# A decoder layer on one core: weight loads in another order, first and last steps laid out anew, shared rows stored into the odd sum

## Chip, cores and metric

The kernel runs on 1 core of one Trainium2 chip. The metric is the device time of the program in microseconds (us), the median of the runs.

## What is computed

One post-norm decoder layer on 16 sequences of 128 tokens and 256 channels, float32:

```python
x = layernorm(x + attn(x, W_qkv, W_o))                  # 16 heads of 16, rotary, rms-normalised q and k, causal
x = layernorm(x + xattn(x, ctx, seg_id, W_kvc, W_dq, W_uq, W_qr, W_uk, W_kr, W_uv, W_o))
                                                        # 16 heads; latent keys/values, window of 8 positions per query
x = layernorm(x + ffn(x, gate_w, w_gate, w_up, w_down, sw_gate, sw_up, sw_down))

# ffn: 16 experts, 4 of them per token, at most 128 tokens each, plus a shared expert
scores = softmax(x @ gate_w.T); topk_w, topk_i = top_k(scores, 4); topk_w /= topk_w.sum(-1) + 1e-20
xg   = xpad[buf]                                        # tokens of each expert, in order, 128 slots
eout = (silu(xg @ w_gate) * (xg @ w_up)) @ w_down * weight_of_slot
y    = zeros.at[buf].add(eout)
shared = (silu(x @ sw_gate) * (x @ sw_up)) @ sw_down    # 352 wide, padded to 384
return y + shared
```

## The kernel before

A tile is one sequence of 128 tokens. Each of the 16 tiles goes through steps: **a** self-attention (project queries and keys, project values, rotary on VectorE, root on GpSimd (POOL), transposes, scores, exponentials, causal mask, values, output, norm), **b** cross-attention (input transposes, latent projections, queries, scores, softmax, values, output, norm), **c** routing (transpose, router product, top 4, rank of each token at its expert, four indirect stores of the row with its weights into `slots_dram`). Then **f**, the shared expert, in 4 units of 512 tokens (products k = 0 to 11, output rows j = 0 to 15), **d**, the 16 experts, and **e**, the sum and last norm in 8 groups of two tiles.

Tiles are pipelined: a Fori loop of 11 turns (i = 5 to 15) holds one step of tiles i, i-1, i-2, i-3 and i-4 each. What comes before and after it is written out call by call, one list for each engine: the order of the calls in a list is the order in that engine's queue, and semaphores join the lists. An engine that waits holds everything behind it.

SyncE's queue (SP) issues nearly all loads and stores. Its list begins with `load_xT(0)` and `wqkv`, then `wo`, the key weights (`uqT`, `ukT`), the latent weights, `load_seg(0)`, `load_x(0)` and `load_rest()`. That last one issues the value weights (`uvT`, `wox` in two halves), `wgate`, `wsh`, `wshd`, waits for the last column of `empty_row`, and stores `empty_row` over 16 blocks of `slots_dram` and the pad of both sums. Only then comes `load_xT(1)`.

The value weights lie in tiles that serve later for other things (`prob_bT`, `ew`, `ewd`); `multiply_wqk()` and `multiply_wvo(n)` fold weight pairs together on TensorE (PE) at the start.

The experts' results are added into two sums in memory, `y_dram[0]` (even experts) and `y_dram[1]` (odd experts), by indirect adding stores, `d_scatter(e)`, each of which waits for the one two before it. `store_rows(t)` first writes the tile's own rows into the even sum and zeros into the odd one. The shared expert's rows stay in SBUF (`y_shared`) and are added by VectorE at the end:

```python
            for g in range(FG):
                eng.wait_ge(y0_in[g], 16)
                if g == 0:
                    eng.wait_ge(f_y, TILES)
                fin = fin_in[0][g]
                eng.tensor_tensor(fin, fin, y_shared[g], ALU.add).then_inc(e_sum, 1)
```

SP fetches the even sum in 8 pieces once all `f_out` are done and the last even scatter has landed, then the odd sum in 8 pieces.

Lines of the profile: L579 transposes, L584 `a_project`, L589 `a_project_v`, L614 `a_scores`, L650 `a_out`, L707 `b_scores`, L736 `b_out`, L766 and L775 shared products, L784 `f_out`, L811 `d_project`, L819 `multiply_wqk`, L833 `multiply_wvo`, L1211 `a_square`, L1641 `a_scale`, L2059 the roots, L2039 the odd sum's add, L2137 `d_scatter`; on SP L378 `load_xT`, L399 `wox` second half, L405 and L408 `empty_row` and the zeros, L455 `swap_latents`, L569 the fetch of the sums.

Of the kernel before, what the change touches and what calls it, by code (L numbers as in the profile page):

```python
# [55 lines left out]
F_UNITS = NTOK // F_TOK  # L56
FJ = 2
# [3 lines left out]
def layer(nc, io, y_out):  # L61
    ctx = ExitStack()
    with ctx:
# [147 lines left out]
        fin_in = (cut((score_b, prob_b)), cut((x2T_all,)))  # L211
        y_shared = [t[:, :] for t in (qk_cos, qk_sin, qk_rot, qk_sq)] + cut((prob_a,))
# [160 lines left out]
        def _(eng):  # L373
# [12 lines left out]
            load(wo, "woT", wo_in)  # L386
            eng.dma_start(uqT, io["uqT"].rearrange("(h d) q -> d h q", d=XHD)).then_inc(wqk_in, 16)
            eng.dma_start(ukT, io["ukT"].rearrange("(h d) q -> d h q", d=XHD)).then_inc(wqk_in, 16)
            load(wkvc2, "wkvc2", wlatent_in)
            load(wdq, "wdq", wlatent_in)  # L390
            eng.dma_start(wkr2[:, :, :], io["wkr2"].rearrange("p (a n) -> p a n", a=2)).then_inc(wlatent_in, 16)
            eng.dma_start(wqr[:, :, :], io["wqr"].rearrange("p (a n) -> p a n", a=2)).then_inc(wlatent_in, 16)

            def load_rest():

                eng.dma_start(uvT, io["uvT"].rearrange("(h d) q -> d h q", d=XHD)).then_inc(wvo_in, 16)
# [3 lines left out]
                load(wgate, "wgateT", wffn_in)  # L400
# [3 lines left out]
                eng.wait_ge(pool_zeros, 1)  # L404
                eng.dma_start(empty_row[:, ROWW - 1:ROWW].bitcast(I32), io["empty_no"]).then_inc(empty_in, 16)  # L405
# [3 lines left out]
                for y in y_dram:  # L409
                    eng.dma_start(y[NTOK:NTOK + P, :], empty_row[:, 0:CM]).then_inc(zeros_out, 16)  # L410
# [51 lines left out]
            def store_rows(t):  # L462
# [1827 lines left out]
```

## Time and profile before

| | |
|---|---|
| median of 3 runs | 603.78 us (602.85 to 607.87) |
| the profiled execution | 605.7 us, span 604.0 us |
| PE busy | 522.4 us (86%) |
| VectorE (DVE) busy | 389.5 us (64%) |
| GpSimd (POOL) busy | 323.2 us (54%) |
| ScalarE (ACT) busy | 308.8 us (51%) |
| DMA | 45.83 MB, mean 76 GB/s |

The span runs from the first to the last instruction that the profiler saw; the profiled execution's own time is 1.7 us longer. Busy shares are means over stages that have different limits, so the stages are to be read one by one.

### The profile page before, as it was taken

Reading aid. Unit: us, or ns where it says so; the run is one execution under the profiler, and the core shown is the slowest. Engines: PE = TensorE matmul, PEld = TensorE weight load, DVE = VectorE, ACT = ScalarE, POOL = GpSimd, SP = SyncE. Lnnn points to the kernel's source line nnn. Section 1 sums busy time; section 2 is a strip of 40 time slices with the busy share of each in tenths; the row PEclk is TensorE's granted clock in tenths of the full one; section 3 lists DMA queues with packets and bytes.
Section 4 is the critical chain, followed back from the end, with each engine's and each line's share of the span. In section 5 each row is a group of like instructions: output and inputs, shape, how many; then the busy total and the mean of one; then the engine's idle time right before and its main releaser. Section 6 shows DMA issues by size and latency. Waiting matters only on the chain.

```text
span 604.0 us, 16522 instructions
## 1 busy us (share of the span) xinstructions
PE 522.4 (86%) x5456; PEld 400.5 (66%) x5456; DVE 389.5 (64%) x1469; ACT 308.8 (51%) x1011; POOL 323.2 (54%) x390
## 2 busy tenths in 40 slices
PE   3308889999999999999999999999989999999700
PEld 1304668787888778887788878887775655766500
DVE  2001486889779797797977979777657353344283
ACT  1003456858558585585764857658544422332214
POOL 2305537668668586685766857665142311254534
PEclk9558999999999999999999999999989999999955
DMA  9980101111111110111101101012033105478583
GB/s 262 266 183 10 32 3 33 47 59 49 55 56 46 56 48 30 52 30 30 48 20 46 34 23 48 21 29 57 2 105 113 39 17 155 93 171 199 69 278 122
DMA packets 61602, 45.83 MB, mean 76 GB/s; under 512 B 16630, under 2 KB 60162, under 8 KB 61568
## 3 DMA queue, kind: packets, MB, share of 16 engines
q1 hardware_dynamic: 54752, 40.20, 23.1%
q0 software_dynamic: 5376, 4.36, 4.0%
q10 hardware_dynamic: 1440, 0.84, 0.5%
q8 instruction: 18, 0.29, 0.2%
q14 instruction: 16, 0.13, 0.1%
HBM read 29.08 MB, written 19.83 MB: 81 GB/s over the span
## 4 chain that ended last, share of the span: by engine, by line
PE 76%; SPq 7%; DMA 6%; ACT 3%; DVE 3%; issue 2%; POOL 2%; ACTq 0%; POOLq 0%; DVEq 0%
PE bank L579 11%; PE bank L707 10%; PE bank L736 8%; PE bank L725 5%; PE bank L690 4%; PE bank L584 4%; PE bank L684 4%; PE bank L766 3%; PE bank L775 3%; PE bank L784 3%; PE bank L614 3%; PE bank L625 3%; PE bank L650 2%; PE bank L798 2%; PE bank L589 2%
## 5 line engine op out<-in xcount | busy, mean ns | idle before, releaser
L1280 ACT ACTIVATE prob_b<-score_b,negmax_b 128x128 f32<-128x128 f32 x256 | 99.3, 396 | 85.8 <-DVE negmax_b L1712 85.8
L2119 POOL DMA_INDIRECT slots_dram<-row,slot_no x64 | 64.6, 1009 | 83.2 <-DVE slot_no L1787 50.4
L2059 POOL TENSOR_TENSOR qk_rs<-qk_ms,minus_half 128x16 f32<-128x16 f32 x32 | 95.8, 2994 | 2.7
L1712 DVE CUSTOM_DVE_ANT_0 score_b<-bank,mask_b 128x128 f32<-128x128 f32 x256 | 56.7, 286 | 31.4 <-PE bank L707 30.9
L584 PE MATMUL bank<-wqkv,xT 128*128 128x512 f32 x64 | 34.1, 659 | 31.6 <-DMA xT<-in_xT 24.5
L736 PE MATMUL bank<-wvo,att_bT 128*128 128x256 f32 x256 | 59.5, 384 | 0.0
L2097 POOL TENSOR_SCALAR_AFFINE_SELECT prob_a<-prob_a 128x512 f32<-128x512 f32 x64 | 45.2, 738 | 13.7 <-ACT prob_a L1242 13.7
L736 PEld LDWEIGHTS bank<-wvo,att_bT 128*128 128x128 f32 x256 | 47.4, 190 | 7.4
L1280 ACT ACTIVATION_READ_ACCUMULATOR prob_b<-score_b,negmax_b 128x1 f32 x256 | 49.9, 195 | 0.0
L2137 POOL DMA_INDIRECT y_dram<-e_out,ex x16 | 24.8, 1552 | 44.9 <-issue 18.6
L1722 DVE TENSOR_TENSOR prob_b<-prob_b,rec_b 128x512 f32<-128x512 f32 x64 | 46.1, 720 | 2.2
L1287 ACT ACTIVATE prob_bT<-bank 128x512 f32<-128x512 f32 x64 | 36.8, 600 | 9.5 <-PE bank L579 7.9
L707 PE MATMUL bank<-k_rot,q_rot 32*128 32x128 f32 x1024 | 41.1, 275 | 0.0
L584 PEld LDWEIGHTS bank<-wqkv,xT 128*128 128x128 f32 x64 | 11.9, 207 | 41.0 <-issue 33.8
L579 PE MATMUL bank<-ident,prob_b 128*128 128x128 f32 x256 | 35.5, 276 | 0.9 <-ACT prob_a L1242 0.5
L707 PEld LDWEIGHTS bank<-k_rot,q_rot 32*128 32x128 f32 x1024 | 35.8, 191 | 0.0
L725 PE MATMUL bank<-prob_bT,v_b 128*64 128x512 f32 x128 | 34.1, 616 | 0.0
L684 PE MATMUL bank<-qcT,wqk 96*128 96x128 f32 x256 | 34.0, 276 | 0.0
L1242 ACT ACTIVATE prob_a<-bank 128x512 f32<-128x512 f32 x64 | 33.1, 619 | 1.3 <-PE bank L614 1.3
L690 PE MATMUL bank<-qcT,wqr 96*128 96x128 f32 x256 | 31.8, 275 | 0.0
L2056 POOL TENSOR_SCALAR qk_ms<-qk_ss 128x16 f32<-128x16 f32 x32 | 6.7, 210 | 46.1 <-DVE qk_ss L1623 43.7
L684 PEld LDWEIGHTS bank<-qcT,wqk 96*128 96x128 f32 x256 | 31.1, 192 | 0.4 <-issue 0.2
(175 smaller groups left out, 1250.6 us busy)
## 6 DMA issues: line engine op xcount, KB each, us to landing
ew<-in_ew SPq DMA_DIRECT2D x12, 352.0 KB
y_dram<-ex SPq DMA_DIRECT2D x18, 128.0 KB, 1.8
slots_dram<-ex SPq DMA_DIRECT2D x16, 136.5 KB, 3.6
ex<-slots_dram SPq DMA_DIRECT2D x16, 136.5 KB, 3.3
ewd<-in_ewd SPq DMA_DIRECT2D x12, 176.0 KB
xT<-in_xT SPq DMA_DIRECT2D x16, 128.0 KB, 2.1
x_in<-in_x SPq DMA_DIRECT2D x16, 128.0 KB, 2.1
ctxT<-in_ctxT SPq DMA_DIRECT2D x16, 128.0 KB, 2.2
```

What stands on the lines that cost most here:

```text
L579: return eng.transpose(out, in_, ident[0:in_.shape[0], 0:in_.shape[0]])
L584: mm = eng.matmul(bk_qk[:, :], xT[:, c, :], wqkv[:, c, 0:2 * CM], start=c == 0, stop=c == CC - 1)
L684: mm = eng.matmul(bk_ql[half][:, P * j:P * j + P], wqk[:, pair], qcT[:, :], start=True, stop=True)
L690: mm = eng.matmul(bk_qx[part][:, P * j:P * j + P], wqr[:, part, P * j:P * j + P], qcT[:, :], start=True, stop=True)
L707: mm = eng.matmul(bk_sb[j][:, P * i:P * i + P], query, key, start=part == 0, stop=part == 3)
L725: mm = eng.matmul(bk_bv[half][KVC * odd:KVC * odd + KVC, :].rearrange("p (j q) -> p j q", q=P), v_b[:, :], heads, start=True, stop=True)
L736: mm = eng.matmul(bk_bo[:, 0:CM], att_bT[:, 4 * half + i, :], wvo[:, 2 * i + half, :], start=half == 0 and i == 0, stop=half == 1 and i == 3)
L1280: ins = eng.activation(prob_b[:, h, :], score_b[:, h, :], ACT.Exp, bias=negmax_b[:, h:h + 1], scale=-1.0, accum_out=den_b[:, h:h + 1])
L1712: ins = eng.tensor_tensor_reduce(score_b[:, h, :], bk_sb[g][:, P * j:P * j + P], mask_b[:, :], -SCALE_B, 3.0e38, ALU.add, ALU.min, negmax_ ...
L1722: eng.tensor_tensor(prob_b[:, heads, :], prob_b[:, heads, :], rec_b[:, heads, None].to_broadcast([P, 4, P]), ALU.mult).then_inc(b_weights, 1)
L2059: eng.tensor_tensor(out, eps_tile, minus_half[:, 0:n], ALU.pow).then_inc(done_s, 1)
L2119: eng.indirect_dma_start(out=slots_dram[:, :], out_offset=bass.IndirectOffsetOnAxis(ap=slot_no[:, k:k + 1], axis=0), in_=row[:, :], in_off ...
```

## The change

The loop bodies of all engines stay as they are; what lies before and after them is laid out anew.

- SP's weight loads are taken apart into `load_out_weights()`, `load_key_weights()`, `load_latent_weights()` (which now has `wgate`), `load_value_weights()`, `load_shared()` and `store_zeros()`, and stand in another order among the tile loads. The four-byte column of `empty_row` is loaded from ScalarE's queue.
- PE, ScalarE, VectorE and POOL get new orders before and after the loop. ScalarE runs one early Exp on a spare column. `b_window(0)` stands first on POOL.
- The PSUM banks of steps f and d are dealt out anew.
- The shared rows of the first 12 tiles (F_STORED) are stored by `store_shared(j)` into `y_dram[1]` as its first contents, where zeros were stored before; zeros go only to tiles 12 to 15 and the pad. `d_scatter(1)` waits for the 12 stores. VectorE adds `y_shared` only for groups 6 and 7.

```diff
-        bk_fg = [bank[6], bank[5]]
+        bk_fg = [bank[2], bank[6]]
         bk_fu = [bank[4], bank[7]]
-        bk_fd = [bank[1], bank[2]]
-        bk_dx = [bank[3], bank[2]]
-        bk_dg = [bank[0], bank[4]]
-        bk_dm = [bank[3], bank[7]]
-        bk_do = [bank[1], bank[7]]
+        bk_fd = [bank[7], bank[1]]
+        bk_dx = [bank[3], bank[5]]
+        bk_dg = [bank[2], bank[4]]
+        bk_dm = [bank[0], bank[0]]
+        bk_do = [bank[7], bank[1]]
...
+            def store_zeros():
+
                 eng.wait_ge(empty_in, 16)
                 for e in range(E):
                     eng.dma_start(slots_dram[e * CAP:(e + 1) * CAP, :], empty_row).then_inc(zeros_out, 16)
-                for y in y_dram:
-                    eng.dma_start(y[NTOK:NTOK + P, :], empty_row[:, 0:CM]).then_inc(zeros_out, 16)
+                for t in range(F_STORED, TILES + 1):
+                    eng.dma_start(y_dram[1][t * P:t * P + P, :], empty_row[:, 0:CM]).then_inc(zeros_out, 16)
+                eng.dma_start(y_dram[0][NTOK:NTOK + P, :], empty_row[:, 0:CM]).then_inc(zeros_out, 16)
...
                 if e < EX_RING:
                     eng.wait_ge(c_sent, 16 * TOPK * TILES)
-                    eng.wait_ge(y_out_s, 16 * TILES)
...
                 eng.dma_start(y_dram[0][bass.ds(t * P, P), :], row[:, 0:CM]).then_inc(row_out_s, 16)
-                eng.dma_start(y_dram[1][bass.ds(t * P, P), :], empty_row[:, 0:CM]).then_inc(y_out_s, 16)
+            def store_shared(j):
+
+                eng.wait_ge(f_y, j + 1)
+                eng.dma_start(y_dram[1][j * P:j * P + P, :], y_shared[j // FJ][:, CM * (j % FJ):CM * (j % FJ) + CM])\
+                   .then_inc(y_out_s, 16)
...
+            load_ctx(0)
             load_seg(0)
+            load_key_weights()
+            load_value_weights()
+            load_xT(1)
+            load_seg(1)
+            load_latent_weights()
+            load_out_weights()
+            load_xT(2)
             load_x(0)
-            load_rest()
-            load_xT(1)
-            load_ctx(0)
-            load_xT(2)
-            load_seg(1)
             load_ctx(1)
+            load_xT(3)
             load_x(1)
-            load_xT(3)
             swap_latents(0)
-            load_xT(4)
-            swap_latents(1)
+            store_zeros()
             load_x(2)
             load_ctx(2)
+            swap_latents(1)
+            load_xT(4)
             load_seg(2)
+            load_shared()
+            store_rows(0)
+            swap_latents(2)
             load_x(3)
-            swap_latents(2)
             load_seg(3)
-            store_rows(0)
             keep_input(0)
             load_ctx(3)
```

PE before the first scores and on to the second step, and after the loop from the last self-attention values on:

```diff
             eng.wait_ge(wqk_sb, 2)
-            a_project(1)
             a_turn(0)
             multiply_wvo(0)
             eng.wait_ge(wvo_sb, 1)
             a_scores(0, 0)
             a_scores(0, 1)
             a_scores(0, 2)
             a_scores(0, 3)
-            a_project_v(1)
+            a_project(1)
             eng.wait_ge(a_exp, 4)
             multiply_wvo(1)
+            a_project_v(1)
+            multiply_wvo(2)
+            a_values(0)
+            a_turn_raw(0)
             eng.wait_ge(chain_a_rope, 3)
             a_project(2)
-            a_values(0)
-            a_turn_raw(0)
-            multiply_wvo(2)
...
+            eng.wait_ge(b_v, 15)
             b_out(13, 0)
+            a_turn_out(15)
             b_out(13, 1)
+            b_queries_latent(14, 1)
+            a_out(15)
+            b_scores(14)
+            b_input(15)
+            f_upper(0)
+            b_latent(15)
...
+            d_turn_mid(14)
+            d_gate_up(15)
             eng.wait_ge(d_out, 13)
+            d_project(14)
+            f_gate(11)
+            d_turn_mid(15)
+            f_upper(11)
+            d_project(15)
             f_out(12)
-            d_gate_up(15)
+            eng.wait_ge(d_out, 16)
             f_out(13)
-            d_turn_mid(15)
             eng.wait_ge(f_y, 13)
-            d_project(14)
-            d_project(15)
-            eng.wait_ge(d_out, 15)
             f_out(14)
```

SP after the loop (new order, beginning): `load_ctx(15)`, gate-up and down loads 0 and 1, `keep_input(12)`, `load_gate_up(2)`, `load_x(15)`, `load_seg(15)`, gate-up loads 3 to 5, `swap_latents(14)`, `load_down(2)`, `swap_latents(15)`, `store_rows(12)`. Before, `swap_latents(15)` stood behind `keep_input(13)` and `store_rows(12)`. Further on, `store_shared(8)` to `store_shared(11)` stand among `load_slots(4)` to `load_slots(6)`, behind `load_slots(0)`, and the last two behind `load_gate_up(8)`.

On the other engines:

```diff
+            eng.wait_ge(pool_zeros, 1)
+            eng.dma_start(empty_row[:, ROWW - 1:ROWW].bitcast(I32), io["empty_no"]).then_inc(empty_in, 16)
             eng.wait_ge(dve_setup, 4)
+            eng.activation(sh_act[:, 0:1], ones_bf[:, 0:1], ACT.Exp)
...
-            for g in range(FG):
+            for g in late_groups:
                 eng.wait_ge(y0_in[g], 16)
-                if g == 0:
-                    eng.wait_ge(f_y, TILES)
+                eng.wait_ge(f_y, FJ * (g + 1))
                 fin = fin_in[0][g]
                 eng.tensor_tensor(fin, fin, y_shared[g], ALU.add).then_inc(e_sum, 1)
             for g in range(FG):
+                eng.wait_ge(y0_in[g], 16)
                 eng.wait_ge(y1_in[g], 16)
-                eng.wait_ge(e_sum, g + 1)
+                if g == late_groups[0]:
+                    eng.wait_ge(e_sum, len(late_groups))
...
+                if e == 1:
+                    eng.wait_ge(y_out_s, 16 * F_STORED)
...
+            b_window(0)
             a_root(0, 0)
             a_root(0, 1)
+            a_causal(0)
             a_root(1, 0)
-            a_causal(0)
             a_root(1, 1)
-            b_window(0)
             a_norm_root(0)
+            a_root(2, 0)
             a_causal(1)
```

## Rows read from the trace of the kernel before

**Rows 1.** Page, part 2: PE's busy tenths in 40 slices of 15.1 us
```profile
PE   3308889999999999999999999999989999999700
```

**Rows 2.** Table of stretches: length, busy us by engine, PEclk, DMA share, GB/s
```profile
0.00:15.00 15.00, 5.37 (x8) 2.52 (x8) 3.56 (x10) 2.15 (x3) 3.11 (x8) 1.00 0.99 262
15.00:30.00 15.00, 4.84 (x32) 4.66 (x32) 1.38 (x2) 1.18 (x2) 5.27 (x3) 0.52 0.94 269
...
60.00:75.00 15.00, 12.12 (x133) 9.55 (x132) 7.06 (x16) 6.90 (x17) 8.83 (x13) 1.00 0.12 32
75.00:90.00 15.00, 13.45 (x213) 10.49 (x213) 12.80 (x52) 7.24 (x26) 5.60 (x7) 1.00 0.01 3
...
200.00:250.00 50.00, 50.00 (x628) 40.42 (x626) 41.63 (x169) 33.17 (x115) 35.51 (x42) 1.00 0.14 44
```

**Rows 3.** Timeline of PE up to the loop: start, duration, instruction, idle before
```profile
15.01 4.84 PE L819 MATMUL bank<-prob_b,score_b 128*96 128x64 f32 x32 [2.52 <-DVE qk_sin L1635]
...
44.35 3.75 PE L584 MATMUL bank<-wqkv,xT 128*128 128x512 f32 x4 [24.50 <-DMA xT<-in_xT]
...
51.53 1.17 PE L614 MATMUL bank<-qT,kT 32*128 32x128 f32 x32 [0.70 <-ACT wvo L1361]
...
65.55 0.95 PE L614 MATMUL bank<-qT,kT 32*128 32x128 f32 x24 [1.22 <-ACT qT L1222]
...
125.53 1.13 PE L650 MATMUL bank<-wo,att_aT 128*128 128x256 f32 x4
```

**Rows 4.** Timeline of SP's queue, first 50 us
```profile
16.71 1.02 SPq L399 DMA_DIRECT2D ewd<-in_wox  x1
...
23.29 1.03 SPq L405 DMA_DIRECT2D ex<-in_empty_no  x1
30.50 7.76 SPq L408 DMA_DIRECT2D slots_dram<-ex  x16
...
39.30 0.46 SPq L378 DMA_DIRECT2D xT<-in_xT  x1
```

**Rows 5.** Table of stretches, after the loop
```profile
430.00:445.00 15.00, 13.42 (x94) 10.72 (x92) 13.26 (x52) 10.75 (x43) 3.29 (x7) 1.00 0.14 43
445.00:460.00 15.00, 12.49 (x155) 9.80 (x152) 6.79 (x46) 4.35 (x18) 7.05 (x10) 0.89 0.35 97
```

**Rows 6.** Waits of PE from 395 us: total, times, longest
```profile
PE bank L707 <- DMA kk_swap<-x_kv: 2.5, 1, 2.5
```

**Rows 7.** Chain that ended last, 400 to 500 us: start, duration
```profile
424.88 3.83 PE bank L707 x128
...
448.07 5.48 PE bank L707 x128
```

**Rows 8.** Timeline of the last 50 us
```profile
566.65 2.75 PE L784 MATMUL bank<-wshd,sh_mid 128*128 128x256 f32 x12
...
567.31 1.55 POOL L2137 DMA_INDIRECT y_dram<-e_out,ex  x1 [2.30 <-DVE e_out L1819]
...
571.18 1.92 SPq L569 DMA_DIRECT2D score_b<-y_dram  x4
...
581.36 0.69 DVE L2039 TENSOR_TENSOR score_b<-score_b,x2T_all 128x512 f32<-128x512 f32 x1
```

**Rows 9.** DMA issues by line: size, us from issue to landing
```profile
ewd<-in_wox SPq DMA_DIRECT2D x1, 1024.0 KB, 10.7
```

**Rows 10.** Timeline of ScalarE, POOL and VectorE, first 30 us
```profile
10.98 1.28 ACT L1211 ACT_TABLE_LOAD   x1 [10.98 <-PE bank L584]
...
14.25 2.92 POOL L2059 TENSOR_TENSOR qk_rs<-qk_ms,minus_half 128x16 f32<-128x16 f32 x1
...
20.54 0.69 DVE L1641 TENSOR_TENSOR qk_pad<-qk_rot,qk_rs 128x512 f32<-128x512 f32 x1 [4.86 <-POOL qk_rs L2059]
```

**Rows 11.** Timeline of SP's queue, 50 to 140 us
```profile
70.81 2.52 SPq L455 DMA_DIRECT2D kk_swap<-x_kv  x4
91.81 0.37 SPq L378 DMA_DIRECT2D xT<-in_xT  x1
```

More of the change, by code:

```diff
@@ L56 @@
 F_UNITS = NTOK // F_TOK
+F_STORED = NTOK // P - F_TILES
 FJ = 2
@@ L498, in _ @@
                 store_rows(i - 4)
+            load_ctx(15)
+            load_gate_up(0)
+            load_gate_up(1)
+            load_down(0)
+            load_down(1)
             keep_input(12)
+            load_gate_up(2)
             load_x(15)
-            load_ctx(15)
-            swap_latents(14)
-            load_gate_up(0)
-            keep_input(13)
-            store_rows(12)
-            load_seg(15)
-            load_down(0)
-            load_gate_up(1)
-            swap_latents(15)
-            load_down(1)
-            load_gate_up(2)
-            store_rows(13)
+            load_seg(15)
             load_gate_up(3)
@@ L861, in _ @@
             a_turn(1)
+            eng.wait_ge(a_v, 2)
+            a_project_v(2)
             eng.wait_ge(a_res, 1)
@@ L868, in _ @@
             b_latent(0)
-            a_project_v(2)
-            b_queries_latent(0, 0)
             b_queries_rope(0, 0)
             b_queries_rope(0, 1)
+            b_queries_latent(0, 0)
             a_values(1)
+            eng.wait_ge(b_nope, 1)
+            b_queries_latent(0, 1)
             eng.wait_ge(b_rot, 2)
             a_turn_raw(1)
-            b_queries_latent(0, 1)
+            a_project(3)
             a_turn_out(1)
+            a_turn(2)
             a_out(1)
+            eng.wait_ge(a_kT, 3)
             b_scores(0)
-            eng.wait_ge(chain_a_rope, 5)
-            a_project(3)
             b_input(1)
-            eng.wait_ge(b_score, 2)
-            a_turn(2)
             multiply_wvo(3)
+            b_latent(1)
             eng.wait_ge(b_score, 3)
@@ L1098, in _ @@
             f_out(6)
+            c_ranks(15)
             eng.wait_ge(f_y, 6)
             f_out(7)
+            f_gate(6)
             f_gate(7)
+            eng.wait_ge(f_y, 7)
             f_upper(7)
@@ L1119, in _ @@
+            d_turn_mid(0)
+            f_out(11)
+            eng.wait_ge(f_y, 11)
             d_project(0)
-            eng.wait_ge(d_xT, 4)
-            f_out(9)
-            eng.wait_ge(d_out, 1)
-            f_out(10)
+            d_turn(3)
+            d_turn_mid(1)
+            d_gate_up(2)
             d_turn(4)
-            d_gate_up(2)
-            d_turn_mid(1)
+            d_project(1)
+            d_turn(5)
+            eng.wait_ge(d_xT, 5)
+            d_turn(6)
             d_gate_up(3)
-            d_turn(5)
@@ L1143, in _ @@
-            d_project(3)
-            d_turn_mid(4)
-            f_gate(10)
-            d_project(4)
-            d_turn_mid(5)
-            f_upper(10)
-            d_project(5)
-            d_turn(7)
-            d_gate_up(6)
-            d_turn(8)
+            d_turn_mid(4)
+            d_project(3)
+            eng.wait_ge(d_out, 3)
+            d_project(4)
+            d_gate_up(6)
+            d_turn_mid(5)
+            d_gate_up(7)
+            eng.wait_ge(d_out, 4)
+            d_project(5)
@@ L1153, in _ @@
+            eng.wait_ge(d_out, 5)
+            f_upper(9)
+            d_turn_mid(6)
+            f_gate(10)
+            eng.wait_ge(d_mid, 8)
+            f_upper(10)
+            d_turn(8)
+            eng.wait_ge(d_midT, 7)
+            d_turn_mid(7)
+            eng.wait_ge(f_mid, 10)
+            d_project(6)
+            d_project(7)
+            d_turn(9)
             eng.wait_ge(f_mid, 11)
-            d_gate_up(7)
-            eng.wait_ge(d_xT, 9)
-            d_turn_mid(6)
             d_gate_up(8)
-            d_turn_mid(7)
@@ L1159, in _ @@
-            d_project(6)
-            d_turn(9)
-            d_project(7)
             d_turn(10)
@@ L2165, in _ @@
             a_root(4, 1)
+            b_window(2)
             c_send(0)
```

577 lines of the change are left out of this document (291 added, 286 removed).

## The prediction

> **What bounds the kernel now.** I read the 40 slices of the page first. TensorE (PE) shows 9 tenths in nearly every slice from the seventh to the thirty-seventh, three to zero in the first three and none in the last two [rows 1]. The table of stretches gives the same in figures: in the loop PE is busy 50.00 of 50 us, and in the first 30 us 5.37 and 4.84 of 15 [rows 2]. So there are three stages with three limits: a start that waits, a body in which only PE work counts, and a tail without PE. I took each by its own view.
>
> Start: PE ends the products for the query-key weights at 19.85 and next works at 44.35, 24.50 us later, released by the load of xT for tile 1 [rows 3]. SP's timeline says why that load is late. It is issued at 39.30 behind every weight, behind a store queue that waits from 23.29 to 30.50 for the four-byte column of empty_row, and behind 16 zero stores that take 7.76 us to issue [rows 4]. The queues are full meanwhile: 262 and 269 GB/s over the first two stretches of 15 us [rows 2].
>
> From 65.55, where the scores of tile 1 start, to 125.53, where the loop's first product starts [rows 3], PE is busy nearly throughout; it is idle 2.88 and 1.55 us in the stretches 60 to 75 and 75 to 90 [rows 2].
>
> Body: 11 turns of the loop, unchanged by the diff but for one DMA less in store_rows(). No PE idle, so nothing to win or lose there.
>
> After the loop: PE is idle 1.58 and 2.51 us in the stretches 430 to 445 and 445 to 460 [rows 5]. The one long wait is 2.5 us for kk_swap [rows 6], and the cross-attention scores after it take 5.48 us against 3.83 for the ones before [rows 7].
>
> Tail: PE ends at 569.40; the first sum rows are fetched from 571.18; the first add of an odd sum row runs at 581.36, and the span ends at 604.0 [rows 8].
>
> **The change, part by part.** The sums run against the profiled execution, 605.7 us with a span of 604.0; it lies 1.9 us above the median of 603.78, and I apply the difference to the median.
>
> 1. Loads ahead of xT(1). Up to and with the value weights the new queue holds xT(0) 128, wqkv 768, ctxT 128, uqT 768, ukT 512, uvT 512 and wox 2048 KB: 4864 KB, or 4.98 MB, and 0.84 MB of constants on ScalarE's queue, 5.82 MB in all. At 262 GB/s for 15 us and 269 after [rows 2] that has passed at 15 + (5.82 - 3.93) / 0.269 = 22.0 us. In the old queue 6.77 MB stand up to the same point: by the same rate 25.6 us, while the second half of wox landed at 16.71 + 10.7 = 27.4 [rows 4, 9], 1.8 us later. So the value weights land at about 24 (bounds 22 and 27.4), and xT(1), 128 KB behind them, at 24 to 25.
>  The Trainium skill (DMA: Bandwidth & Descriptors, Specifications) puts the HBM limit of a core at about 358 GB/s; as an estimate from that figure the same bytes would have passed at some 16 us. The trace's 262 and 269 speak against it for these loads, and a scale that is ready only at 21.2 leaves little of it to gain.
>
> 2. First tile. qk_pad(0) is ready at 20.54 + 0.69 = 21.2 [rows 10]. b_window(0) now stands ahead of the two roots on POOL; its four instructions need some 3 us from the constants' landing at 11.0, so the roots start at 14.0 instead of 14.25: nothing. The early Exp takes the 1.28 us of the table load [rows 10] out of the first square: gain at best 1.3, spent on POOL behind b_window(0); I take nothing. a_turn(0) then runs at the low clock, 1.7 us, to 23 or 24. multiply_wvo(0) follows at 24.2: 1.08 us at the high clock, 2.2 at the low one, copy 0.6: scores of tile 0 at 27.0, before 51.53 [rows 3]: 24.5 us earlier.
>
> 3. Tile 0 to tile 1. Before, 51.53 to 65.55 = 14.0 us, but there a_project(1) was done already. Now: scores 2.0, a_project(1) at the low clock 3.75 [rows 3], square 0.6, sums 0.7, two roots of 0.2 + 2.9 [rows 10] 6.3, scale 0.7, turn 1.1, copies 1.1, hand-overs 0.3: 16.5. Scores of tile 1 at 43.5, 22.0 us earlier. PE's own work in it, some 13 us, fits beneath.
>
> 4. Tile 1 to the loop. 60.0 us before, with a_project_v(2) (1.1 us) and some 2.4 us of idle in it (the idle of 60 to 90 less what lies before 65.55). The first now runs earlier, a good half of the second is filled by a_project(3), a_turn(2) and b_latent(1) moved up: 57.5. The loop starts at 101.0, 24.5 us earlier.
>  What hides the zeros: 22 stores (16 slot blocks, 4 row blocks of the odd sum, a pad of each sum) at 7.76 / 16 = 0.49 us [rows 4] are 10.7 us of SP's time. They stand between swap_latents(0) and load_x(2), load_ctx(2), swap_latents(1), load_xT(4). In the old trace those places are 73.3 (70.81 + 2.52) and 91.81 [rows 11]: 18.5 us for 10.7 of stores, so they fit. If that gap shrank by more than 7.8 us, each us more would cost one. c_send(0), which waits for all 22, is over 30 us later. load_shared() lies beside the loop's first turns. store_rows(0) now stands ahead of swap_latents(2) and waits for ScalarE's c_row_copy(0), behind c_router_exp(0): about 2 us of slack before the loop's b_scores(2). Cost nothing, bounds 0 and 3.
>
> 5. After the loop. swap_latents(15) no longer stands behind keep_input(13) and store_rows(12), so the 2.5 us [rows 6] and the 5.48 - 3.83 = 1.65 us of slow scores [rows 7] can go: 4.2. Shared products (f_upper(0), f_gate(0)) move into the softmax gaps: of the 1.58 us [rows 5] perhaps 1. In front of swap_latents(14) stand now six gate-up loads (2.2 MB, 8 us at 269 GB/s); before, one. b_scores(14) comes 4.7 us later than before, behind b_out(13), and that covers them. Together 5 gained, bounds -2 (the swap late, or new waits in the changed bank order) and 7.6.
>
> 6. Rows of the odd sum. store_shared() writes 12 x 128 KB; 16 zero row stores go. On DVE six of the eight y_shared adds of 0.69 us go: 4.1 us of work, worth nothing, since the chain from 581.36 is released by the fetch of the odd sum, 10.2 us after the first fetch was issued [rows 8], and the old adds fitted into that time. d_scatter(1) and all POOL work behind it now wait for the twelfth row; f_out(11) runs ahead of d_project(0), so the row is down before e_out(1): nothing.
>
> 7. End. SP's fetch started 1.8 us after PE's end, held by the scatter issued at 567.31 [rows 8]. Now four f_out (1.3 us each) follow d_project(15), two more than before, so the scatters land within PE's own time and f_down opens the fetch at once: gain 1.7, bounds 1 and 2.6. From the fetch to the end, 32.8 us, nothing changes.
>
> Sum: 24.5 + 5 + 1.7 = 31.2. 603.8 - 31.2 = 572.6, forecast 573.
>
> **The rivals.**
> A. The start wins less: the value weights keep their 27.4 and the clock stays low. Two more matters decide: 3.4 us of landing, and PE's clock. The row at 44.35 shows four passes at 0.94 us each after the long idle [rows 3], twice the later time, and the stretch 15 to 30 has a granted clock of 0.52, that is 1.2 GHz for most of it [rows 2]. New idle pieces lie around a_turn(0), multiply_wvo(0) and the copy. If these held the clock at 1.2 GHz to the scores of tile 1, the 13 us of PE work there would take 26 and become the chain: 27 + 26 = 53 instead of 43.5, gain 15: 582. With the weights late alone, 576. The Trainium skill (TensorE: Matmul & The Clock Gate, Part 1) says that the low clock is the default and that activity releases it; the trace agrees with the 0.52 above.
> B. SP becomes the bound of the second step: the zeros, 10.7 us, push ctxT(2), swap(1) or xT(4) past their use. For: my steps are shorter than the old ones. Against: 7.8 us of slack. Price about 6: 579.
> C. The gap at the swaps stays or moves: part 5 gives 0 or -2: 578 to 580.
> D. Slower than before: d_scatter(1) waits for twelve rows whose stores stand on SP behind load_slots(0) (all sends) and load_gate_up(8) (the first expert's products), and each scatter, product result and slot load behind it stops. Up to a delay of some us the expert queue absorbs it; from there each us costs one. To end slower than before it must wait 31 us longer, to about the time when the eighth expert is due. Nothing in the trace asks for that.
> E. The load order does nothing because PE's first wait was only moved, to the value weights at 40 or later. It needs half the measured rate: scores of tile 0 at 42.8, 8.7 us earlier, and 6.7 from parts 5 and 7: 588.
>
> **How the numbers follow.** Forecast 0.60 (568 to 577), A 0.14, B 0.08, C 0.09, D 0.01, E 0.01; better than forecast, with all idle gone (gain 37), 0.07: 566. The range 566 to 583 takes in the bounds of parts 1 to 5 as far as they are likely together. About 1%, 6 us, is what a measurement here tells from no change. Faster by more: 0.97; within: 0.015; slower: 0.015.
>
> **What would show it.** PE's longest wait shrinks from 24.5 us to under 5; xT(1) lands at 24 to 25; scores of tile 0 at 27, of tile 1 at 43.5; first product of the loop at 101; steps of the loop still 25.06 us apart. No wait for kk_swap over 0.5 us after the loop; the fetch within 0.3 us of PE's end; 32 to 33 us from there to the end. Wrong would be: a PE wait between 45 and 95 (B), a scores group of over 5 us after the loop (C), or POOL idle before its second scatter (D).

## The result and the profile after

The changed kernel takes 572.82 us, median of 4 runs (571.31 to 576.22), against 603.54 (602.85 to 607.87) for the kernel before in the same session: ratio 0.948, 95% interval 0.942 to 0.954. The forecast was 573.0. The profiled execution took 573.95 us with a span of 572.2; its parts are compared with those of the 604.0 us span before.

Page, part 2, of the changed kernel: PE's busy tenths, one slice being 14.3 us. It answers to [rows 1]: of the three poor slices at the start (3, 3 and 0 tenths) one is left, and the end looks as it did.

```profile
PE   3899899999999999999999999999999999999600
```

Table of stretches of the changed kernel, with the columns of [rows 2]. The third line is the stretch from the scores of tile 1 to the loop, the last three answer to [rows 5].

```profile
0.00:15.00 15.00, 5.29 (x14) 2.96 (x14) 4.25 (x10) 2.08 (x3) 4.99 (x12) 0.96 1.00 247
15.00:30.00 15.00, 12.27 (x80) 9.31 (x80) 0.69 (x1) 5.00 (x10) 6.42 (x5) 0.50 0.80 215
42.42:102.49 60.07, 56.52 (x728) 45.44 (x728) 45.24 (x157) 38.01 (x121) 34.99 (x40) 1.00 0.36 93
200.00:250.00 50.00, 50.00 (x627) 40.33 (x626) 41.72 (x168) 33.21 (x115) 35.43 (x43) 1.00 0.12 33
405.00:420.00 15.00, 15.00 (x200) 12.24 (x200) 12.73 (x61) 9.35 (x40) 5.05 (x9) 1.00 0.05 14
420.00:435.00 15.00, 15.00 (x176) 9.81 (x175) 9.76 (x58) 7.51 (x27) 4.07 (x4) 1.00 0.02 3
435.00:450.00 15.00, 15.00 (x68) 10.82 (x67) 8.43 (x25) 8.18 (x29) 5.72 (x7) 1.00 0.26 77
```

From 15 to 30 us PE is now busy 12.27 us where it was busy 4.84, at a granted clock of 0.50, which is its 1.2 GHz. In the loop nothing changed. After the loop PE has no idle left in the 45 us where it had 1.58 and 2.51 in 30.

PE's timeline up to the second step (start, duration, instruction, idle before it and its releaser), against [rows 3]:

```profile
14.16 5.35 PE L856 MATMUL bank<-prob_b,score_b 128*96 128x64 f32 x32 [2.49 <-DMA prob_b<-in_ukT]
21.55 1.94 PE L610 MATMUL bank<-ident,qk_pad 128*128 128x128 f32 x8 [2.04 <-DVE qk_pad L1682]
23.42 1.98 PE L870 MATMUL bank<-prob_bT,ew 128*64 128x256 f32 x8
26.09 2.09 PE L645 MATMUL bank<-qT,kT 32*128 32x128 f32 x32 [0.70 <-ACT wvo L1399]
28.11 3.38 PE L615 MATMUL bank<-wqkv,xT 128*128 128x512 f32 x4
...
42.42 0.95 PE L645 MATMUL bank<-qT,kT 32*128 32x128 f32 x24
```

The wait of 24.50 us for xT(1) has disappeared: behind the wait for the first weights (wqkv), 7.22 us (7.12 before), the longest waits of the start are 2.49 and 2.04 us. Where the 31.8 us of the two spans lie:

| | before | after | gain | forecast |
|---|---|---|---|---|
| scores of tile 0 | 51.53 | 26.09 | 25.4 | 24.5 |
| from there to scores of tile 1 | 14.02 | 16.33 | -2.3 | -2.5 |
| from there to the loop | 59.98 | 60.07 | -0.1 | +2.5 |
| the loop, 11 turns | 275.77 | 275.70 | 0.1 | 0 |
| loop's end to PE's end | 168.10 | 161.31 | 6.8 | 5 |
| PE's end to the first fetch | 1.78 | 0.03 | 1.7 | 1.7 |
| fetch to the end | 32.82 | 32.67 | 0.2 | 0 |

SP's queue of the changed kernel in the first 100 us, the zeros and the issues on both sides of them, against [rows 4, 11]:

```profile
14.70 1.79 SPq L380 DMA_DIRECT2D xT<-in_xT  x1
...
45.96 3.42 SPq L464 DMA_DIRECT2D kk_swap<-x_kv  x4
49.42 8.04 SPq L417 DMA_DIRECT2D slots_dram<-ex  x16
57.51 3.44 SPq L419 DMA_DIRECT2D y_dram<-ex  x5
60.98 0.88 SPq L420 DMA_DIRECT2D y_dram<-ex  x1
61.91 0.83 SPq L458 DMA_DIRECT2D x_in<-in_x  x1
62.78 0.43 SPq L449 DMA_DIRECT2D ctxT<-in_ctxT  x1
63.26 3.39 SPq L464 DMA_DIRECT2D kk_swap<-x_kv  x4
66.69 0.58 SPq L380 DMA_DIRECT2D xT<-in_xT  x1
```

There is hardly a pause between 45.96 and 67.27. The product that needs this last load, xT(4), starts at 69.87.

Chain that ended last, the cross-attention scores after the loop; in [rows 7] the second group took 5.48 us, and ahead of it lay the wait of [rows 6]:

```profile
406.19 3.78 PE bank L738 x128
...
425.17 3.78 PE bank L738 x128
```

Timeline of the end (PE, POOL, SP, VectorE), against [rows 8]:

```profile
534.05 5.45 PE L821 MATMUL bank<-wshd,sh_mid 128*128 128x256 f32 x24 [0.69 <-DVE sh_mid L1841]
...
535.21 1.55 POOL L2181 DMA_INDIRECT y_dram<-e_out,ex  x1 [1.00 <-DVE e_out L1860]
...
539.53 0.89 SPq L600 DMA_DIRECT2D prob_b<-y_dram  x2
...
543.54 5.15 SPq L600 DMA_DIRECT2D x2T_all<-y_dram  x8
...
542.27 1.48 DVE L2073 TENSOR_TENSOR prob_b<-prob_b,prob_a 128x512 f32<-128x512 f32 x2 [7.88 <-DMA prob_b<-y_dram]
549.56 0.69 DVE L2081 TENSOR_TENSOR score_b<-score_b,x2T_all 128x512 f32<-128x512 f32 x1 [5.81 <-DMA x2T_all<-y_dram]
```

The last scatter is issued 4.3 us ahead of PE's end, so the fetch opens with it. Then VectorE stands 5.81 us for the first piece of the odd sum, whose load is issued 4.0 us after that of the first even piece.

### The profile page after: what moved, and what is told of

It is laid out like the page before. It is cut to its first block, busy times and chain, and to the rows that moved or that the text cites. A ratio compares the mean times of both kernels' runs of the same rounds, so it can differ in the third digit from the quotient of the medians.

```text
span 572.2 us, 16500 instructions
## 1 busy us (share of the span) xinstructions
PE 520.3 (91%) x5456; PEld 400.2 (70%) x5456; DVE 384.5 (67%) x1463; ACT 310.3 (54%) x1012; POOL 322.5 (56%) x390
## 3 DMA queue, kind: packets, MB, share of 16 engines
q1 hardware_dynamic: 54608, 40.20, 24.5%
## 4 chain that ended last, share of the span: by engine, by line
PE 85%; POOL 4%; DVE 3%; DMA 3%; issue 2%; ACT 1%; ACTq 1%; SPq 1%; POOLq 0%; DVEq 0%
PE bank L610 13%; PE bank L738 11%; PE bank L767 9%; PE bank L756 5%; PE bank L721 5%; PE bank L715 5%; PE bank L615 5%; PE bank L799 3%; PE bank L821 3%; PE bank L810 3%; PE bank L835 3%; PE bank L656 3%; PE bank L645 3%; PE bank L681 3%; PE bank L848 2%; PE bank L620 2%
## 5 line engine op out<-in xcount | busy, mean ns | idle before, releaser
L610 PEld LDWEIGHTS bank<-ident,prob_b 128*128 128x128 f32 x256 | 29.7, 145 | 3.4 <-DVE prob_b L1763 1.9
L721 PEld LDWEIGHTS bank<-qcT,wqr 96*128 96x128 f32 x256 | 29.8, 192 | 1.2 <-ACT qcT L1300 1.0
```

Of the source, the lines that this page charges most:

```text
L610: return eng.transpose(out, in_, ident[0:in_.shape[0], 0:in_.shape[0]])
L721: mm = eng.matmul(bk_qx[part][:, P * j:P * j + P], wqr[:, part, P * j:P * j + P], qcT[:, :], start=True, stop=True)
```

## The experiments

Each kernel is the changed one with the edit named; all compute the whole layer. Times are medians; ratios are to the kernel before on the same chip.

**New start, old end.** What stands after the loop on each engine, the banks of steps f and d, and the odd sum's first contents as before:

```diff
+            keep_input(12)
+            load_x(15)
             load_ctx(15)
+            swap_latents(14)
             load_gate_up(0)
+            keep_input(13)
+            store_rows(12)
+            load_seg(15)
+            load_down(0)
             load_gate_up(1)
-            load_down(0)
+            swap_latents(15)
             load_down(1)
-            keep_input(12)
...
-            swap_latents(14)
             load_down(2)
-            swap_latents(15)
-            store_rows(12)
-            store_shared(0)
...
```

> The new order up to the loop, the old one behind it (old banks of steps f and d, zeros stored by the row stores, all shared rows added at the end). Theory: the two ends add up. The start's gain in the two traces is 125.53 - 102.49 = 23.0 us, so 603.5 - 23.0 = 580.5; the wait for kk_swap (2.5 us) and the 5.5 us scores after it come back. Rival: what the start gains is partly given back after the loop, since the softmax gaps there are set by other engines: then it stands above 584.

Measured: 581.81 us, ratio 0.964 (0.960 to 0.968), 9.0 more than the changed kernel. The loop starts at 102.65 (102.49 in the changed kernel), PE ends at 545.11, the fetch opens 1.76 later. So start and end don't touch each other, and the end with its layout is worth 5.5 us up to PE's end and 1.7 from there to the fetch. Behind the fetch this trace is 1.0 us longer than the changed kernel's, but the kernel before, with the same end, took 32.82 us there, so that part is no gain of the edit. No run takes the end apart: what its banks, SP's order and the engines' orders give each stays open. The wait for kk_swap is back, in the waits of PE after the loop (total, times, longest):

```profile
PE bank L728 <- DMA kk_swap<-x_kv: 2.1, 1, 2.1
```

**Old start, new end.** All five engines' lists before the loop as before, SP's with them:

```diff
-            load_ctx(0)
-            load_seg(0)
+            load_out_weights()
             load_key_weights()
+            load_latent_weights()
+            load_seg(0)
+            load_x(0)
             load_value_weights()
+            load_shared()
+            store_zeros()
             load_xT(1)
-            load_seg(1)
-            load_latent_weights()
-            load_out_weights()
+            load_ctx(0)
             load_xT(2)
-            load_x(0)
+            load_seg(1)
...
```

> The old order up to the loop on all engines and in SP's queue, the new one behind it. One piece of the new start stays: the four-byte column of empty_row is loaded from ScalarE's queue, so SP does not wait 6.2 us for it in front of the zero stores; against that stand 22 zero stores instead of 18 (2 us). Theory: the new end gives 8.7 us (168.10 to 161.32 from the loop's end to PE's end, and 1.9 behind it) and the column some 4: 591. Rival, if the end's gain came from the start's earlier loads: 599.

Measured: 594.57 us, ratio 0.985 (0.982 to 0.988). The end's gain stays whole, but the loop starts at 122.98, 2.55 us earlier than before and not the 4 expected; PE's long wait is back at 21.79 us. Against the kernel before, this end alone gains 9.1 us and the start alone 21.9; both together gained 30.7.

**Only SP's start as before**, the other engines' new (the same diff as above, SP alone).

> The changed kernel with SP's old order before the loop alone: all weights and the zeros ahead of xT(1); the engines keep their new orders. Theory (the load order makes the start): SP reaches xT(1) at about 34, it lands at 38 to 39, a_project(1) runs then, and the scores of tile 1 come at 53 instead of 42.4: 11 us more, 584. Rival (the engines' new order hides the late tile): under 577.

Measured: 589.76 us, ratio 0.977 (0.974 to 0.981), 16.9 more than the changed kernel. PE's timeline:

```profile
27.11 1.94 PE L610 MATMUL bank<-ident,qk_pad 128*128 128x128 f32 x8 [10.05 <-DVE qk_pad L1682]
...
42.72 3.78 PE L615 MATMUL bank<-wqkv,xT 128*128 128x512 f32 x4 [10.10 <-DMA xT<-in_xT]
```

One wait has become two. The second is the load, issued at 36.29 behind the zeros. The first one I had not counted: POOL's new list begins with b_window(0), which waits for seg(0); the old queue issues that at 13.62 and it reaches POOL at 17.1, so the roots run 5.7 us late (19.96 in place of 14.25 [rows 10]).

**Only SP's start new**, the other engines' lists before the loop as before:

```diff
+            a_project(1)
             a_turn(0)
...
             a_scores(0, 3)
-            a_project(1)
+            a_project_v(1)
...
-            b_window(0)
             a_root(0, 0)
             a_root(0, 1)
-            a_causal(0)
             a_root(1, 0)
+            a_causal(0)
             a_root(1, 1)
+            b_window(0)
```

> The changed kernel with the old orders before the loop on TensorE, ScalarE, VectorE and POOL; SP's new order stays. Theory (both parts are needed, since SP's load of seg for tile 1 waits for b_window(0), which stands on POOL behind the roots and the causal mask of tile 1 here): xT(2) and the latent weights are issued only at about 43, a_project(2) waits, the scores of tile 1 come at 55 to 57, 586. Rival (SP's order alone does it): 575 or less.

Measured: 592.6 us, ratio 0.983 (0.980 to 0.987), 19.8 more than the changed kernel. The scores of tile 0 stand at 28.96, near the new place, and then

```profile
22.53 3.75 PE L615 MATMUL bank<-wqkv,xT 128*128 128x512 f32 x4 [5.71 <-DMA xT<-in_xT]
...
48.35 3.75 PE L615 MATMUL bank<-wqkv,xT 128*128 128x512 f32 x4 [14.94 <-DMA xT<-in_xT]
```

xT(2) is waited for 14.94 us. SP's queue shows nothing between 16.4 and 41.16, where load_seg(1) goes out:

```profile
14.56 1.77 SPq L380 DMA_DIRECT2D xT<-in_xT  x1
41.16 0.34 SPq L454 DMA_DIRECT2D seg<-in_seg  x1
```

load_seg(1) waits until b_window(0) has read seg(0). The old list has b_window(0) behind the roots of tile 1, and its last instruction on POOL ends at 41.13:

```profile
40.45 0.68 POOL L2123 TENSOR_SCALAR mask_b<-mask_b 128x128 f32<-128x128 f32 x1 [0.20 <-POOL mask_b L2121]
```

 Loops: 117.97 with SP's part undone, 120.64 with the others' undone, 122.98 with both, 102.49 with neither. Either half of the start alone gives back 2.3 or 5.0 us of 20.5: they are not two gains but one. (That SP's half gives 2.3 and the others' 5.0 depends on this pair of lists; it says nothing of either by itself.)

**The slack of the zeros.** The 16 zero blocks are stored, waited for, and stored again:

```diff
                 for e in range(E):
                     eng.dma_start(slots_dram[e * CAP:(e + 1) * CAP, :], empty_row).then_inc(zeros_out, 16)
+                eng.wait_ge(zeros_out, 16 * E)
+                for e in range(E):
+                    eng.dma_start(slots_dram[e * CAP:(e + 1) * CAP, :], empty_row).then_inc(zeros_out, 16)
```

> The changed kernel with the 16 slot blocks zeroed twice in the same place of SP's queue, the second time after the first has landed: some 8 us of issuing and 3 to 4 of waiting more, 11.5 in all. By the prediction the gap there had 7.8 us of slack, so the cost is 3.7 us: 576.5. Rival from the trace of the changed kernel: load_xT(4) is issued at 66.69 and its product runs at 69.87, so the slack is used up already and nearly all of it, 10 to 11 us, comes out: 583 to 584.

Measured: 585.73 us, ratio 0.969 (0.966 to 0.972), 12.9 more. xT(4) goes out at 77.83 and not at 66.69, and PE waits for it:

```profile
80.34 3.75 PE L618 MATMUL bank<-wqkv,xT 128*128 128x512 f32 x4 [9.08 <-DMA xT<-in_xT]
```

Of 11.1 us delay 9.1 are waited; the scores of tile 2 were 1.2 later than in the changed kernel anyway. That leaves a slack of some 0.8 us where the prediction had 7.8. The rest of the 12.9 us is mostly slower products: the 1.2 us were lost ahead of the wait, where a query product took 3.18 us and not 2.05, and the product behind the wait took 3.75 us and not 1.88, at a granted clock of 0.83 from 80 to 95 us.

**The zeros behind xT(4).**

```diff
-            store_zeros()
             load_x(2)
             load_ctx(2)
             swap_latents(1)
             load_xT(4)
+            store_zeros()
```

> The changed kernel with the stores of zeros moved behind load_xT(4) on SP (they stood ahead of load_x(2), load_ctx(2), swap_latents(1) and load_xT(4)); all else as in the changed kernel. The run with doubled zeros put the slack of load_xT(4) at about 0.8 us, so SP's order is nearly late there. In the changed kernel PE is idle 3.55 us of the 60.07 from scores(1) to the loop, and the waits that the trace names in it (1.25 on prob_b, 0.82 on qcT, 0.74 on qT) are for VectorE and ScalarE, not for a transfer. If the zeros cost nothing as they stand (prediction, part 4), the time is that of the changed kernel, 572.8 (571.5 to 574), and the interval stays 60 us plus or minus what the clock does. Rival: the zeros' place holds xT(4) up as the slack suggests and the interval falls by 1 to 3 us, to 570 to 572 in all. The slack of load_xT(4) grows from under 1 us to some 10.

Measured: 575.42 us (574.23 to 577.42), ratio 0.954 (0.952 to 0.956). No gain: no wait for a load appears on PE in either kernel between the scores of tile 1 and the loop, so a slack of 0.8 was enough. From the scores of tile 1 (41.87) to the loop (105.19) it takes 3.2 us more than in the changed kernel, while PE's waits named there are the same, and the granted clock was lower: 0.84 in the stretch 42 to 63, 1.00 in the changed kernel.

```profile
42.00:63.00 21.00, 19.74 (x263) 16.81 (x264) 11.13 (x23) 6.82 (x15) 11.28 (x14) 0.84 0.11 30
```

**The odd sum as before**: zeros in all its rows, no store_shared(), eight adds on VectorE.

```diff
-        early_groups, late_groups = list(range(F_STORED // FJ)), list(range(F_STORED // FJ, FG))
+        early_groups, late_groups = list(range(0)), list(range(FG))
...
+                eng.dma_start(y_dram[1][bass.ds(t * P, P), :], empty_row[:, 0:CM]).then_inc(y_out_s, 16)
```

> The changed kernel with the shared rows kept in SBUF and added by VectorE for all eight groups, zeros stored into the odd sum by the row stores, no wait of the second scatter for twelve rows; orders as in the changed kernel. Theory: the six adds saved (4.1 us) lay beside the fetch, so nothing: 573, with the first odd add still 10.2 us after the first fetch. Rival: the adds counted, 575 to 577; or the wait of the second scatter counted, 571 or less.

Measured: 575.84 us (575.57 to 575.98), ratio 0.954 (0.951 to 0.956), 3.0 above the changed kernel, but not where the edit lies. From the loop's start to PE's end it takes 436.85 us, against 437.01, and from the fetch 32.63 against 32.67. The trace is longer ahead of the loop (104.29 for 102.49), where this edit only takes four stores out of SP's queue: the query products at 47.16 and 50.13 took 3.17 and 1.61 us, in the changed kernel 2.05 and 1.06, and the granted clock from 42 to 50 us was 0.87 for 1.00. So in the stages that it touches the stored rows cost and bring nothing, as forecast.

**b_window(0) behind the first roots**, and load_seg(1) behind the latent and output weights:

```diff
-            load_seg(1)
             load_latent_weights()
             load_out_weights()
+            load_seg(1)
...
-            b_window(0)
             a_root(0, 0)
             a_root(0, 1)
+            b_window(0)
```

> The changed kernel with b_window(0) behind the two roots of tile 0 on POOL, and SP's load of seg for tile 1 behind the latent and output weights. Theory: the roots start at 12.3 instead of 14.0, qk_pad(0) is ready 1.5 us earlier, and the value weights (landed at 22.3) become the last: scores of tile 0 some 1.1 us earlier; the rest of the start is PE work, so up to 1.1 us of gain: 571.7. Rival: nothing, since POOL's two roots of tile 1 and the low clock set the next step anyway: 572.8.

Measured: 573.74 us (572.95 to 574.96), ratio 0.950 (0.947 to 0.953). The scores of tile 0 and tile 1 do come 1.1 and 1.2 us earlier (25.01, 41.22). From there the query products are slow once more, 3.18 and 1.60 us at a granted clock of 0.80 from 42 to 50 us, and the loop starts at 102.95. In time it can't be told from the changed kernel.

**Without the early Exp.**

```diff
-            eng.activation(sh_act[:, 0:1], ones_bf[:, 0:1], ACT.Exp)
```

> The changed kernel without the early Exp of one column that loads ScalarE's table ahead of its first work. Prediction, part 2: that edit is worth nothing, as ScalarE's first real activation waits for data anyway. The table load then stands ahead of the first activation after the table is needed: 1.3 us, of which nothing is seen as long as the product that it waits for is later. Expected 572.8 (571.5 to 574), scores(0) at 26.1 plus or minus 0.5. Rival: the load comes at the first Square or Exp on the path to scores(0), and that is 1.3 us later, 574.1.

Measured: 573.72 us (571.51 to 576.0), ratio 0.952 (0.949 to 0.954), and 572.0 us of span. The first square comes at 12.24 in place of 10.85, the scores of tile 0 at 26.34 in place of 26.09: 1.4 us on ScalarE end as 0.25 on PE, because POOL's window stands between: the first root starts at 14.65 in place of 14.40, behind a window that began 0.4 us later for its constants.

**Alternating fetches.** The pieces of the even and the odd sum by turns, and the two remaining y_shared adds directly ahead of their group:

```diff
-            for n, y_in in enumerate((y0_in, y1_in)):
+            for n in range(2):
                 eng.wait_ge(d_added[n], 16 * E // 2)
-                yv = y_dram[n][0:NTOK, :].rearrange(tokens, p=P, j=FJ)
-                for g in late_groups + early_groups if n == 0 else range(FG):
+            for g in range(FG):
+                for n, y_in in enumerate((y0_in, y1_in)):
+                    yv = y_dram[n][0:NTOK, :].rearrange(tokens, p=P, j=FJ)
```

> The changed kernel with the fetch of the two sums in turn, group by group, both waits ahead of it, groups 6 and 7 adding their shared rows in their own turn. Theory (the tail is set by the wait for the first piece of the odd sum, 10.0 us after the fetch begins, and then by VectorE's 1.66 us a group): the first pair is there after 4 to 5 us, the last pair after some 17 by the 276 GB/s of that slice; 4 us less, 569. Rival (the 4 MB of the fetch set the end, whatever the order): under 1 us of change.

Measured: 568.85 us (567.99 to 570.08), ratio 0.943 (0.940 to 0.945). The first odd add runs 3.5 us after the fetch has begun, not 10.0:

```profile
541.27 0.69 DVE L2080 TENSOR_TENSOR score_b<-score_b,x2T_all 128x512 f32<-128x512 f32 x1 [8.61 <-DMA x2T_all<-y_dram]
```

Not all of the 6.6 is kept. VectorE stands 0.99 us once more, and the two late adds now stand between the others, 1.3 us; from the fetch to the end it is 28.5 us against 32.7. The span is 5.9 us shorter: 4.2 from here, 2.2 from a clock that rose sooner in the start, where this kernel is the changed one word for word, less 0.5 between loop and PE's end.

**Fetches ahead of PE's end**: five pieces of the even sum as soon as the last even scatter has landed; SP no longer waits for f_down, only for the last use of x2T_all.

```diff
-            eng.wait_ge(f_down, TILES)
...
+            eng.wait_ge(d_added[0], 16 * E // 2)
+            for g in late_groups + early_groups[:3]:
+                fetch(0, g)
+            eng.wait_ge(d_added[1], 16 * E // 2)
+            eng.wait_ge(f_mid, 12)
+            for g in range(FG):
+                fetch(1, g)
+                if 3 <= g + 2 < FG - len(late_groups):
+                    fetch(0, g + 2)
```

> The changed kernel with the end laid out anew: the even sum (complete after the add of expert 14) is fetched for five groups before TensorE has ended, as its buffers are free by then; the rest of the fetches alternate between the odd and the even sum; SP waits for the last gate/up products (x2T_all is free then) and not for the last down product. In the changed kernel the fetch starts with the end of TensorE and the first odd add follows 10.0 us later, the last instruction 22.6 us after that; the run with alternating fetches (568.85) had 3.5 us to the first odd add, and 25.0 from there, for 0.99 us without data and the two adds of the shared rows (1.3) that then stood between the others. Here the last add of expert 15 is issued 4.3 us before TensorE's end and lands some 1 us before it, so the first odd group can be on its way 0.7 us before that end: first odd add about 2.5 to 3.5 us after TensorE's end, end 22.6 us after it, tail 25.1 to 26.1 in place of 32.7: 566 (565 to 567.5). Rival: the adds into the sums and the fetches share the queues and the first odd group lands no earlier than in the run with alternating fetches: tail 26.6 to 28.5, 567 to 569.

Measured: 569.4 us (568.73 to 570.41), ratio 0.944 (0.942 to 0.946). From PE's end to the last instruction it takes 26.5 us (28.5 with alternating fetches, 32.7 in the changed kernel), between the 26.1 of my expectation and the 26.6 of the rival. The median doesn't show it (569.4 for 568.85), nor do the spans (567.4 for 566.3): of the two profiled executions the loop of this one starts at 102.61 and that of the other at 100.25, and behind the loop PE takes 162.59 us where it took 161.31 in the changed kernel, with two waits for slots of experts (0.44 and 0.39 us) that stand ahead of the edit. In the chain that ended last, the last scatter takes 4.95 us from issue to the fetch that it releases, beside the fetches already under way; I had counted with some 3.3:

```profile
536.61 4.95 DMA y_dram<-e_out,ex
541.58 2.79 DMA x2T_all<-y_dram
```

**PE's first waits filled.** On the kernel above (`fetch_early`); products of ones, read by nobody, in three waits of the first tile:

```diff
+            def fill(n):
+                for _ in range(n):
+                    eng.matmul(bank[5][:, 0:P], ones_bf[:, :], ones_bf[:, :], start=True, stop=True)
+            eng.wait_ge(dve_setup, 4)
+            fill(32)
             eng.wait_ge(wqkv_in, 16)
             a_project(0)
             a_project_v(0)
+            fill(20)
             eng.wait_ge(chain_a_rope, 1)
             multiply_wqk()
+            fill(24)
```

> The kernel of fetch_early with products of ones that nobody reads (128x128 bf16, into a free bank) put into three waits of TensorE in the first tile: 32 ahead of a_project(0), 20 behind a_project_v(0), 24 behind multiply_wqk. The traces of the changed kernel and its variants show the granted clock at 0.50 from 15 to 26 us and 0.82 to 1.00 from 26 to 42; the same a_project(1) took 3.38 us in one and 1.98 in another, and the two products of queries around 47 us 3.1 us in most and 4.8 to 5.6 in three. If it is TensorE's idle time in the first 26 us that keeps the clock at its lower level, a_project(0) (3.59 us) and multiply_wqk (5.35) run at about half their time, scores(1) comes 14.3 us after scores(0) instead of 16.3, and no dip follows at 47 us: scores(0) 24 to 25.5 (the value weights land at 22.3 and hold it), the loop starts at 98 to 100 instead of 102.6, and the time is 565 to 567.5 against 569.4 of fetch_early. Rival: the low clock has nothing to do with the idle time, and the fills only take TensorE's time where they outlast the wait: each of them some 0.1 us, 569.4 to 571.

Measured: 570.8 us (568.11 to 573.99), ratio 0.946 (0.943 to 0.950): not faster than without. PE's timeline:

```profile
2.89 3.23 PE L884 MATMUL bank<-ones_bf 128*128 128x128 bf16 x32 [2.89 <-DVE ones_bf L1883]
7.00 1.99 PE L623 MATMUL bank<-wqkv,xT 128*128 128x512 f32 x4 [0.88 <-DMA wqkv<-in_wqkvT]
...
13.94 3.69 PE L864 MATMUL bank<-prob_b,score_b 128*96 128x64 f32 x32 [2.97 <-DMA prob_b<-in_ukT]
...
28.50 3.78 PE L623 MATMUL bank<-wqkv,xT 128*128 128x512 f32 x4
```

The clock does answer to the filling: the first product takes 1.99 us where it took 3.65, and in none of the unfilled kernels under 3.41. The key products at 13.94 took 3.69 us for 5.35, but that shows nothing: in unfilled kernels they took anything from 2.90 to 5.35. And nobody downstream can use the faster first product. ScalarE and VectorE have their sums at 10.4 instead of 12.3, POOL is in b_window(0) until 14.2; that starts only at 11.26, released by a load (the profile names one on ScalarE's queue, row<-in_token_no), and the first root starts at 14.59 (14.50 without the filling). And a_project(1) at 28.50 is at the low level again, so the scores of tile 1 stand at 43.49. Both theories were half right: PE work ahead of a product did raise the clock at which it ran, and removing some of the idle early buys nothing here.

## Why the prediction was right, and where it was not

- *What bounds the kernel.* The one wait for xT(1) carried most of the time. But the two runs that undo one half of the start show that the load order alone gives 2.3 us, and the engines' orders alone 5.0: each needs the other. Under the engines' old lists load_seg(1) waits for b_window(0) in front of all later loads. PE's wait for xT(2) behind it is 14.94 us of the 18.2 by which the loop starts later in that run. Where load_seg(1) stands further back (the run with the window behind the first roots), b_window(0) need not be the first on POOL; no run moves load_seg(1) alone under the old lists. The prediction's sum was made with both in place, so its size is right. It costed b_window(0) at nothing as an edit on POOL and did not name what it frees on SP, which is the step that it missed.
- *Part 1.* The value weights landed at 22.3 (issued at 13.52, 8.8 from issue to landing), near the 22.0 that the rate alone gave and not at 24; xT(1) landed at 22.8 (24 to 25 forecast), 5 us before PE took it. Rival A did not come: the weights were early, and the clock, 0.50 from 15 to 30, was back at its upper level before the scores of tile 1.
- *Part 2.* Scores of tile 0 at 26.09, forecast 27.0. With the weights there in time the turn and the product of the value weights followed one another at once, 21.55 and 23.42.
- *Part 3.* 16.33 us, forecast 16.5, with a_project(1) at the low clock as reckoned.
- *Part 4 failed in two places.* The interval stayed at 60.07 (57.5 forecast). Work went down as reckoned, 57.46 to 56.52 us of PE, but the idle that should fall by 1.4 rose from 2.52 to 3.55. The waits are for VectorE's prob_b (1.25), ScalarE's qcT (0.82) and qT (0.74), so products moved ahead did not fill them. And the slack of the zeros was 0.8 us, not 7.8. I had set 10.7 us of stores against an 18.5 us gap and left out what else now stands in it: load_x(2), load_ctx(2) and swap_latents(1), 4.8 us; the stores took 12.5 us and swap_latents(0) 0.9 more. That gives 0.3. The slack was just enough, so the cost was nothing as said, for a reason that was wrong; rival B was a microsecond away, not seven, and its chance of 0.08 too small.
- *Part 5* gave 6.8 and not 5. The terms of 4.2 came (no wait for kk_swap, 3.78 us scores). PE's work after the loop fell from 162.17 to 159.49 us, 2.7 where I had 1.65 for the slow scores, and its idle from 5.93 to 1.82, 4.1 where I had 2.5 and 1: the forecast was 1.0 short in the one and 0.6 in the other. The six gate-up loads ahead of swap_latents(14) did not hold it. (The prediction says that one stood there before; in the old list load_gate_up(0) came behind it.)
- *Part 6*: nothing, as the run with the old odd sum shows. POOL's second scatter at 493.04 waits for e_out, not for the stored rows: no rival D.
- *Part 7*: 1.75 us and 32.67 us, as forecast.

The errors had both signs: +0.9 and +0.2 in the first tiles, -2.6 to the loop, +1.8 after it. A sum of 31.2 against 31.8 is closer than its terms, and that much of it is luck: part 4 was 2.6 us too high, and parts 1 to 3 and 5 together were 2.9 too low.

## What to carry to other kernels

A load's slack in a hand-written queue is the gap less everything that now stands in it, each at its own issue time, and not the gap less the part that was moved. An order on one queue and the release of a buffer on another engine are one change: try each half by itself before giving either the credit. Where two sums or operands are fetched for an add, alternate their pieces; here the first add came 6.6 us sooner and 4.2 were kept.

## What the runs showed of the hardware

- PE's clock differed in the first 60 us from kernel to kernel, and no run here shows why. In kernels whose first lists are the same or nearly so, a_project(1) took 3.38 us in one and 1.98 in another, and the two query products around 47 us 3.1 us in some and 4.8 to 5.6 in four. The loop's start moved with it from 100.25 to 105.19 (changed kernel 102.49), more than most single edits here are worth. Below 2 or 3 us, the parts of the trace behind the loop's start were the better measure.
- The Trainium skill (TensorE: Matmul & The Clock Gate, Part 1) says that activity releases the clock. The filled waits agree: the first product fell from 3.65 to 1.99 us after 3.23 us of filling. The clock had fallen back at 23.81, after waits of 2.97, 1.94 and 0.99 us: the value product there took 1.97 us, as against 1.08 at the upper level.
- The same four small stores of swap_latents() took SP 2.4 to 4.1 us to issue, and a 16-block store of zeros 7.8 to 10.9; the longest of these, 10.69 and 10.92 us, stood right behind the weight loads.
- A scatter with fetches beside it took 4.95 us until it released its reader. I had reckoned with some 3.3; in the kernel before, with no fetch beside it, the even scatter issued at 567.31 released the fetch at 571.18, 3.9 us later [rows 8], so the fetches account for about 1.1 us at most.
